# A four-block transformer kernel on 8 cores: one head pair's projections moved from phase 1 to phase 0

## What was changed

Two constants' lines of the schedule change. `AHEAD` goes from 2 to 3, so that 11 pairs are aimed at by the end of phase 0 in place of 10; pair 11, next in order, has the buffer "odd", which pair 5 leaves after step 384. `PACE` goes from 415 to 457 in phase 0 and from 510 to 470 in phase 1. All of it acts through `make_schedule` and `fill`.

```diff
-AHEAD = 2
+AHEAD = 3
 PAIR = 8 * 8 * 216 + 4 * 32 * 56 + 60
-PACE = (415, 510, 590, 590)
+PACE = (457, 470, 590, 590)
 MOST = (600, 850, 850, 850)
```

## What the kernel has to compute

```python
x = x + attn_a(layernorm(x), Wq, bq, Wk, bk, Wv, bv, Wo, bo, head_mask)  # 16 heads of 64
x = x + ffn(layernorm(x), base_w, base_b, lora_A, lora_B, router_w, router_b)
x = x + attn_b(layernorm(x), W_query, W_key, W_val, W_out)               # 16 heads of 64
x = x + ffn(layernorm(x), base_w, ...)                                   # the same weights

def attn(h):      # per head
    q, k, v = h @ Wq.T + bq, h @ Wk.T + bk, h @ Wv.T + bv
    return (softmax(q @ k.T / 8) * mask) @ v @ Wo.T + bo
def ffn(h):       # the top 2 of 8 experts, weighted, on a dense layer
    return h @ base_w.T + base_b + 2 * sum_e weight_e * (h @ lora_A[e]) @ lora_B[e]
```

## The kernel as it stood

| | before |
|---|---|
| median of three runs | 2609.79 us |
| the profiled execution | 2610.37 us |
| its span on the slowest core | 2608.8 us (cores 2591.3 to 2608.8) |
| TensorE busy | 2425.8 us, 93% |
| ScalarE busy | 2211.0 us, 85% |
| VectorE busy | 1437.0 us, 55% |
| GpSimd busy | 429.6 us, 16% |
| one exponential (L1222) | 1114 ns and 1107 ns mean, 2048 of them |
| chain that ended last | TensorE 86%, ScalarE 5%, issue 4%, DMA 2% |

### Its profile

One profiled execution on the slowest core, in us unless ns is written; L12 is line 12 of the kernel. 1 busy time (PEld: TensorE's weight loads), 2 busy tenths in 40 slices (PEclk: granted clock), 3 DMA queues, 4 the chain that ended last, 5 costly groups with the idle time before them and its releaser, 6 DMA issues.

```text
span 2608.8 us, 118247 instructions; the slowest of 8 cores (2591.3 to 2608.8 us)
## 1 busy us (share of the span) xinstructions
PE 2425.8 (93%) x49688; PEld 1508.1 (58%) x49952; DVE 1437.0 (55%) x3304; ACT 2211.0 (85%) x2164; POOL 429.6 (16%) x519
## 2 busy tenths in 40 slices
PE   5999999998999889998999999999899999999897
PEld 3655666655565656665556666655566665666443
DVE  6455555444656565553556655655455555554475
ACT  5899999988899889989888888888888889888731
POOL 3000010001122222011112211121111011101233
PEclk9999999999999999999999999999999999999999
DMA  6222231123333332112033332231422123212644
GB/s 171 55 52 49 54 60 31 27 44 70 67 77 79 81 80 64 32 40 51 20 86 58 72 69 60 56 60 45 99 64 48 45 64 64 64 36 81 156 102 113
DMA packets 238586, 172.58 MB, mean 66 GB/s; under 512 B 203248, under 2 KB 203248, under 8 KB 238064
## 3 DMA queue, kind: packets, MB, share of 16 engines
q0 software_dynamic: 38944, 108.30, 16.0%
q1 hardware_dynamic: 198544, 56.69, 12.7%
q10 hardware_dynamic: 576, 0.02, 0.0%
HBM read 115.95 MB, written 33.55 MB: 57 GB/s over the span
## 4 chain that ended last, share of the span: by engine, by line
PE 86%; ACT 5%; issue 4%; DMA 2%; DVE 1%; DVEq 1%; SPq 0%; POOL 0%; another core or an unknown queue 0%; ACTq 0%; POOLq 0%
PE psO L939 19%; PE psF L975 17%; PE psB L918 13%; PE psA L918 10%; PE psF L971 9%; PE psF L994 7%; PE psF L1011 7%; ACT s_pbuf L1222 5%; PE psF L1003 1%; PE psF L1017 1%; DMA s_tok<-x 1%; DMA s_wow<-wo_b 1%; DMA s_aoT<-s_tok 0%; PE psA L1011 0%; PE psO L994 0%
## 5 line engine op out<-in xcount | busy, mean ns | idle before, releaser
L1222 ACT ACTIVATE s_pbuf<-psB,s_negb 128x1024 bf16<-128x1024 f32 x1024 | 1140.4, 1114 | 265.1 <-PE psO L939 241.0
L1222 ACT ACTIVATE s_pbuf<-psA,s_negb 128x1024 bf16<-128x1024 f32 x1024 | 1134.0, 1107 | 12.4 <-PE psA L918 7.0
L939 PE MATMUL psO<-s_vaug,s_pbuf 64*128 64x65 bf16 x26624 | 560.5, 191 | 8.0 <-issue 5.9
L939 PEld LDWEIGHTS psO<-s_vaug,s_pbuf 64*128 64x128 bf16 x26624 | 535.9, 95 | 29.1 <-issue 10.7
L975 PE MATMUL psF<-s_tok,s_wset 128*128 128x512 bf16 x1992 | 517.0, 384 | 10.1 <-DVE s_qt L1055 5.2
L918 PE MATMUL psB<-s_qt,s_kt 64*128 64x256 bf16 x3328 | 329.5, 276 | 51.5 <-ACT s_pbuf L1222 43.8
L918 PE MATMUL psA<-s_qt,s_kt 64*128 64x256 bf16 x3328 | 326.6, 272 | 18.5 <-issue 1.9
L975 PEld LDWEIGHTS psF<-s_tok,s_wset 128*128 128x128 bf16 x1992 | 163.0, 98 | 233.4 <-issue 100.5
L918 PEld LDWEIGHTS psB<-s_qt,s_kt 64*128 64x128 bf16 x3328 | 98.2, 94 | 331.5 <-issue 314.4
L1108 DVE COPY s_osum<-psO 128x260 f32<-128x260 f32 x256 | 109.7, 429 | 306.6 <-PE psO L939 303.5
L971 PE MATMUL psF<-s_wset,s_tok 128*128 128x128 bf16 x4032 | 269.9, 220 | 1.3 <-issue 1.3
(11 more groups left out here) (216 smaller groups left out, 2209.7 us busy)
## 6 DMA issues: line engine op xcount, KB each, us to landing
s_xr<-x POOLq DMA_DIRECT2D x48, 512.0 KB, 5.4
mid<-s_xr POOLq DMA_DIRECT2D x32, 512.0 KB, 3.4
s_tok<-x SPq DMA_DIRECT2D x16, 512.0 KB, 21.4
s_xr<-mid POOLq DMA_DIRECT2D x16, 512.0 KB, 4.3
y<-s_xr POOLq DMA_DIRECT2D x16, 512.0 KB, 3.6
s_tok<-mid POOLq DMA_DIRECT2D x16, 512.0 KB, 6.8
y<-s_tok POOLq DMA_DIRECT2D x16, 512.0 KB, 3.5
s_wset<-wq_a POOLq DMA_DIRECT2D x16, 256.0 KB, 4.2
```

What stands on the lines that cost most here:

```text
L939: mm = q.matmul(psO[:, r * 512 + a * 65:r * 512 + (a + 1) * 65], pbuf[64 * r:64 * r + 64, o:o + 128], vb[64 * r:64 * r + 64, v0 + hh * 65: ...
L1222: q.activation(pbuf[:, (n % RING) * 1024:(n % RING + 1) * 1024], psS[n % 2][:, :], AF.Exp, bias=negb[:, c % 8:c % 8 + 1], scale=0.125).the ...
```

## Measured

Run time went up by 0.62%.

The changed kernel is slower: the ratio to the kernel before is 1.0062, 95% interval 1.0044 to 1.008 (median 2626.7 us against 2614.5 us, 16 runs of each; the medians hold some disturbed runs, the ratio doesn't). The forecast was no change that counts, 2607 us.

A forecast was written before the change was run, and what follows sets the result against it. The prediction took TensorE and ScalarE both to limit the kernel. Phase 0 was to pay 8 us and phase 1 to give back 11, so -3 us, from 2610 to 2607 us, range 2593 to 2622.

The forecast's parts named there:

- 8 us for phase 0: Phase 0: the added head pair lengthens it by about 8 us, at 0.33 to 0.40 of its filler.
- 11 us for phase 1: Phase 1: losing the pair gives back 8 to 12 us, at 0.40 to 0.55; 11 us in the sum.
- the stall of 6.2 us near the start of phase 1: Near the start of phase 1: a 6.2 us stall that should stay after the change.
- the step between phases: Phase 1 against phase 0: 16 us longer for 49 us more filler, so a third shows.
- TensorE and ScalarE both limit phase 0: Attention phases: both engines limit; in phase 0 ScalarE was busy 537 and TensorE 554 of 586 us.
- a part of the pair hides: Phase 0: only filler that doesn't fit beside the exponentials lengthens it, 0.33 to 0.40 of the pair's.
- 26 us of the pair's matmuls: One head pair's projections, L975 and L971, moved from phase 1 to phase 0, cost TensorE 26 us.
- busy 554 of 586 us: Phase 0: TensorE has no room, being busy 554 of 586 us; the ground for the strongest way to slower.
- the amount moved: Filler moved from phase 1 to phase 0: about 21 us of the schedule's own time each way.
- phases 2 and 3: The phases other than 0 and 1 keep their work.
- The strongest way to slower: All 26 us lengthen phase 0, phase 1 gives back only 8: 2628 us; chance of slower 0.14.

## Looking back

### Why the prediction was wrong

It gave 2607 us, 2593 to 2622, and no change; measured was a ratio of 1.0062, some 16 us slower. It added 8 us for phase 0 and took off 11 us for phase 1; measured were 12.8 us more and 0.7 us more (means of the cores).

- **The main cause: phase 1 gave nothing back.** The prediction had it 8 to 12 us shorter for a head pair less; it took 602.4 us against 601.7. This is the step that failed most. It treated filler as a sum that shortens the phase evenly. In fact filler costs by the chunk, which is what is laid in one place for each two steps: up to about 860 ns of it is nearly free, and what is above is paid nearly in full. The moved pair was the only projection that could be laid in the first 64 steps of phase 1, as the next pair's buffer is held by the pair then running. Nearly empty chunks rose from 33 to 50, and what was missed there came later in chunks of 1700 ns. So the filler above 860 ns a chunk stayed at 57 us of the schedule's time (58 before), though 19 us less were laid.
- **What shows it.** With the cap on catch-up filler in phase 1 (`MOST`) lowered from 850 to 520 ns a step, the same 11877 matmuls took 585.9 us on average in place of 602.4. With phase 1's filler line (`PACE`) at 510 in place of 470 they took 624.4 us, 23 us more than before the change with one pair less. With phase 0's line put back to 415, so that the pair is in phase 1 again, the first seven pairs of phase 1 took 503 us in place of 528 for the same filler (211 and 210 us), and 5 of their chunks were nearly empty in place of 39. (The whole phase took 612.7 us, as tiles were left over for its end, where 10 us of filler took 38 us.) So it is shown that the time hangs on how evenly filler is laid, and that the pair's absence makes it uneven. That the held buffer is the reason is read from the schedule and from L975, which doesn't run in the first 64 steps of the changed phase 1 (53 matmuls before); no run gave the next pair another buffer.
- **A stall hid part of the loss.** The prediction had the stall of 6.2 us near the start of phase 1 stay. It stood on six of eight cores before and on none after (last section). On the two cores that never had it, phase 1 grew from 596.0 and 595.7 us to 601.4 and 603.3. That these did not stay level, with the filler above 860 ns level, the measure above does not explain; it stays open. That phase 1 came out level on average is in part luck.
- **Phase 0's cost was mis-sized: 8 us forecast, 12.8 measured** (13 between the averages of three profiles each). The price was read from the step between phases. The window for phase 0 began at 52 us, 12 us ahead of its first exponential at 63.96, so the phase was read as 586 us and the step to phase 1 as 16 us for 49 us of filler, a third. Cut rightly, it took 573 us and the step is 30 us, 0.6 per us of filler; for the pair's 21 us that makes 13. That this meets the measurement is partly luck: by the filler that the schedule really laid, 212.7 and 249.6 us, the step is 0.8 per us, and the 19 us moved would cost 15. With the caps of both phases at 520 ns, phase 0 took 579.0 us with the pair, which puts about 5 of the 13 on catch-up chunks and 8 on the amount, roughly.
- **Right: TensorE and ScalarE both limit phase 0, and a part of the pair hides.** 13 of the 26 us of the pair's matmuls showed. But "busy 554 of 586 us" was no measure of room: TensorE's busy time in phase 0 rose only from 540 to 553 us (means of the cores) for a pair of 26 us. The Trainium skill, Perfetto Trace Analysis, Identifying Performance Opportunities, says that matmul busy share doesn't tell how near TensorE is to its limit, since pipelined instructions look smaller in the trace; this trace agrees. The change of ScalarE's waits, 31.2 to 42.8 us for TensorE, told more of what the phase would pay.
- **Nearly right: the amount moved,** 21 us forecast, 19 by the schedule. **Right: phases 2 and 3** kept their work and their times within about 1 us.
- **The strongest way to slower was named but given 0.14.** It had phase 0 pay all 26 us and phase 1 give back 8, and ended at 2628 us. The measured time is close to that by luck: it came from half the first and none of the second.
- `AHEAD` does nothing in either kernel: in phase 0 the tiles bring no filler for TensorE, so a ready projection is always taken, whatever the aim. The schedule made with it changed alone is the same, item for item. All of the effect is `PACE`.

### What to carry to other kernels

Filler beside a bound engine has a price per gap and not per phase: find the size up to which a gap is nearly free (here about 860 ns for two steps), and count what lies above it. Before moving filler earlier, ask what is left to lay in the place it comes from while the other filler waits; an empty gap is lost room, and a catch-up cap far above the line (850 against 470) turns it into waits. Work left for a point with no steps beside it costs its whole chain of waits: with only phase 1's line lowered, 10 us of filler laid behind that phase took 38 us. The cap of 520 ns in phase 1, without moving the pair, gave 0.9943 of the time before. The Trainium skill, Perfetto Trace Analysis, Identifying Performance Opportunities, suggests interleaving regimes whose limits differ; here filler stands between the steps already, and how evenly it was laid decided.

### What the runs showed of the hardware

The 6.2 us stall before the change was a tiny VectorE instruction beside three adds of GpSimd. From the timeline of the kernel before:

```profile
640.82 6.29 POOL L1413 TENSOR_TENSOR s_xr<-s_xr,s_bob 128x1024 f32<-128x1024 f32 x3
641.16 5.97 DVE L1119 TENSOR_TENSOR s_rec<-s_rec,s_maskb 128x4 f32<-128x4 f32 x1
```

The multiply of 128x4 has a median of 164 ns over 128 instances; this one took 5.97 us and ended as the GpSimd adds did, of about 2.1 us each. L1119 (least, median and most ns) on this core and on core 1, one of the two whose phase 1 began without the stall:

```profile
L1119 DVE TENSOR_TENSOR s_rec<-s_rec,s_maskb x128: 162/164/5972, 76.4 to 1243.5; 128x4 f32<-128x4 f32 x128
...
L1119 DVE TENSOR_TENSOR s_rec<-s_rec,s_maskb x128: 161/164/1444, 75.2 to 1231.0; 128x4 f32<-128x4 f32 x128
```

In the changed kernel the same three adds ran at 651.19 us, in a gap of VectorE's work, and L1119 never took more than 1.93 us (2.09 on any core):

```profile
651.19 6.28 POOL L1413 TENSOR_TENSOR s_xr<-s_xr,s_bob 128x1024 f32<-128x1024 f32 x3 [3.81 <-DMA s_xr<-x]
...
657.07 0.43 DVE L1110 TENSOR_TENSOR s_osum<-s_osum,psO 128x260 f32<-128x260 f32 x1
```

With only phase 1's line lowered, L1119 took 4.22 us once on core 1, beside two such adds in a row. So the small instruction waited for as many adds as stood in a row, and was not let in between them.

The Trainium skill, SBUF — State Buffer, SBUF: two separate sides, has VectorE and GpSimd share one pair of ports, which one of them holds alone; the overlap fits it, but no run here moved the adds on purpose.
